# Attention and mixture-of-experts kernel: statistics and bf16 parts of the first two units kept apart, and a new order of the opening

## What was changed

Unit 1 has statistics tiles of its own (stats2, mv2, rs2) and writes its parts into a stretch of the tile prob. DVE takes the statistics of units 0 and 1, then their four norms, then the statistics of unit 2, and only then waits for the gate and makes the constants; PE no longer waits for those constants at its start. PE makes the keys of unit 0 before the transposes of unit 1, and transposes unit 2 before the memory read of unit 0. POOL takes the deviation and norms of unit 2, and then clears the sum rows, before it waits for any part of unit 1. SyncE loads x of unit 1 ahead of the weights and the shared expert's weights ahead of the stores; of unit 1 it stores head 0 alone, and ACT issues the seven other stores. All ks of head 0 are staged by SyncE (before, six copies by ACT). In the first block SyncE's load of x of the fourth unit stands behind the second head's staging and that of the fifth unit behind the third head's staging and row maxima; the statistics and norm of the fourth unit come seven places (of eight in a step) later.

```diff
--- before.py
+++ after.py
@@ -153,6 +153,10 @@
     def xT_of(a):
         return (xnT, xn2T)[a]
+    parts_in_prob = prob[:, 3].rearrange("p q t -> p (q t)").bitcast(BF16)[:, 0:(NQ + 1) * PARTS * UT]
+    FIRST_PARTS = [parts[:, :], parts_in_prob.rearrange("p (q s t) -> p q s t", q=NQ + 1, s=PARTS)]
+    FIRST_STATS = [(stats, mv, rs), (stats2, mv2, rs2), (stats, mv, rs)]
     identf, iota16, iotap, ebase, cnt, zero = (keep[k] for k in ("identf", "iota16", "iotap", "ebase", "cnt", "zero"))
     QK, XM, SUM, XN2, XS = (scratch[k] for k in ("QK", "XM", "SUM", "XN2", "XS"))
     X2 = SUM[0][0:T].rearrange("(u t p) d -> u t p d", t=2, p=P)
@@ -299,6 +303,13 @@
         return 0 if h == 0 else 1 if h < 4 else 2
+    def first_parts_to(a, h):
+        dst = QK[h // 4:h // 4 + 1, h % 4].rearrange("o q (s d) t -> (o d) (q s) t", d=DH)
+        return dst[:, :, a * UT:(a + 1) * UT]
+    def first_parts_of(a, h):
+        return FIRST_PARTS[a][h * DH:(h + 1) * DH].rearrange("p q s t -> p (q s) t")
     def runs(g, lo, hi):
         return lo <= g < hi if isinstance(g, int) else True
@@ -335,9 +346,6 @@
             kk = src[:, NQ].rearrange("o r t -> (o r) t")
             for to, n in ((0, 3), (3, 2), (5, 1)):
                 sp.dma_start(qs[to * DH:(to + n) * DH, k], q[0:n * DH]).then_inc(s_stage[k], 16)
-            if g == 0:
-                return
             for to, part in enumerate((0, 0, 0, 1, 1, 2)):
                 sp.dma_start(ks[to * DH:(to + 1) * DH, k], kk[part * DH:(part + 1) * DH]).then_inc(s_stage[k], 16)
@@ -369,12 +377,12 @@
                     stage_head(b, k, g)
                 if runs(g, 2, NG + 2):
                     max_rows(g - 2, (k + 2) % 4)
-                if k == 0 and b == 0:
+                if k == 1 and b == 0:
                     load_x(3)
                     store_xm(0)
                 if k == 0 and b >= 3:
                     store_x2(b - 3)
-                if k == 1:
+                if k == (2 if b == 0 else 1):
                     if b + 4 < NU:
                         load_x(b + 4)
                     if b + 1 < NU:
@@ -384,13 +392,11 @@
                     if b >= 3:
                         store_xn2(b - 3)
-        def store_split(a):
+        def store_split(a, heads):
             wait(s_parts, 2 * a + 2)
-            for h in range(NH):
-                dst = QK[bass.ds(2 * (a // 2) + h // 4, 1), h % 4].rearrange("o q (s d) t -> (o d) (q s) t", d=DH)
-                sp.dma_start(dst[:, :, bass.ds((a % 2) * UT, UT)],
-                             parts[h * DH:(h + 1) * DH].rearrange("p q s t -> p (q s) t")).then_inc(s_qkf[qk_of(h)], 16)
+            for h in heads:
+                sp.dma_start(first_parts_to(a, h), first_parts_of(a, h)).then_inc(s_qkf[qk_of(h)], 16)
         def chain(n):
@@ -404,9 +410,9 @@
                 store_xn2(NU - 1)
         load_x(0)
+        load_x(1)
         sp.dma_start(w_sb[:, :, D:D + P], wk).then_inc(s_w, 16)
         sp.dma_start(w_sb[:, :, 0:D], wq).then_inc(s_w, 16)
-        load_x(1)
         sp.dma_start(w_sb[:, :, D + P:], wv).then_inc(s_w, 16)
         sp.dma_start(mem_sb[:, 0:P], memory).then_inc(s_w, 16)
         sp.dma_start(mem_sb[:, P:P + 1], memory_norm).then_inc(s_w, 16)
@@ -414,11 +420,10 @@
         sp.dma_start(rw_sb[:], router_w).then_inc(s_eb, 16)
         sp.dma_start(eb_sb[:], e_bias.partition_broadcast(P)).then_inc(s_eb, 16)
         sp.dma_start(ebase[:], scratch["c_ebase"]).then_inc(s_eb, 16)
-        store_split(0)
-        store_split(1)
         for k in ("sgu", "sdn", "sdnr"):
             sp.dma_start(keep[k][:], shared[k]).then_inc(s_ws, 16)
+        store_split(0, range(NH))
+        store_split(1, (0,))
         for b in range(NB + 1):
             body(b)
         return chain
@@ -576,7 +581,9 @@
                                              None).then_inc(s_sct[c % 2], 16)
         def of_a(a):
-            return {-24: [lambda: rstd(a, mv, rs, s_mv, s_rst, s_rstd)], -23: [lambda: norm(a, 0), lambda: norm(a, 1)],
+            later = 7 if a == 3 else 0
+            return {-24 + later: [lambda: rstd(a, mv, rs, s_mv, s_rst, s_rstd)],
+                    -23 + later: [lambda: norm(a, 0), lambda: norm(a, 1)],
                     10: [lambda: split(a, 0)], 12: [lambda: elu(a, 1)], 16: [lambda: split(a, 1)],
                     18: [lambda: store_split(a)], 21: [lambda: elu(a, 0)], 31: [lambda: add_x(a)]}
@@ -594,14 +601,12 @@
                         stage_v(b, k, g)
                     at(8 * k + p)
-        for a in range(2):
-            rstd(a, mv, rs, s_mv, s_rst, s_rstd)
+        for a in range(3):
+            rstd(a, *FIRST_STATS[a][1:], s_mv, s_rst, s_rstd)
+        for t in range(2):
+            norm(2, t)
         elu(0, 1)
         elu(0, 0)
-        wait(s_parts, 4)
-        rstd(2, mv, rs, s_mv, s_rst, s_rstd)
-        for t in range(2):
-            norm(2, t)
         clear_sums()
         elu(1, 1)
         elu(1, 0)
@@ -757,45 +762,51 @@
         def front():
-            for a in range(2):
+            def xT_out(a):
                 for t in range(2):
                     copy_front(xT_of(a)[:, :, t * P:(t + 1) * P], BANK_OF_T[a][t].rearrange("p (c t) -> p c t", c=DC), s_xnTp,
                                2 * a + t + 1, s_xnT)
-            for a in range(2):
-                if a > 0:
-                    split_done(2 * a - 1)
+            def k_out(a):
                 copy_front(qf[:, NQ], BANK_OF_K[a][:, 0:UT], s_proj, 3 * a + 1, s_qf)
-                for n, j in enumerate((1, 0)):
-                    if a > 0:
-                        split_done(2 * a - 1 + n)
-                        act.wait_ge(s_rl, n + 1)
-                        act.sem_inc(s_acf, 1)
-                    copy_front(qf[:, 2 * j:2 * j + 2], BANK_OF_Q[a][j].rearrange("p (q t) -> p q t", q=2), s_proj,
-                               3 * a + 2 + n, s_qf)
-                    if a == 0:
-                        elu_of(0, j)
-                        relu_of(0, j)
+            def q_out(a, j):
+                copy_front(qf[:, 2 * j:2 * j + 2], BANK_OF_Q[a][j].rearrange("p (q t) -> p q t", q=2), s_proj,
+                           3 * a + 3 - j, s_qf)
+            xT_out(0)
+            k_out(0)
+            xT_out(1)
+            for j in (1, 0):
+                q_out(0, j)
+                elu_of(0, j)
+                relu_of(0, j)
+            split_done(1)
+            k_out(1)
+            for j in (1, 0):
+                split_done(2 - j)
+                act.wait_ge(s_rl, 2 - j)
+                act.sem_inc(s_acf, 1)
+                q_out(1, j)
             for a in range(2):
                 act.wait_ge(s_proj, 7 + a)
                 act.activation(v_all[:, 2 * a:2 * a + 2], BANK_OF_V[a][:, 0:UT].rearrange("p (t f) -> p t f", t=2), ACT.Copy,
                                scale=gate[:, 3:4]).then_inc(s_v, 1)
-            for j in (1, 0):
-                elu_of(1, j)
-            act.wait_ge(s_qkf[0], QK_DMAS[0] * 2)
-            act.sem_inc(s_acf, 1)
-            act.wait_ge(s_cst, 6)
-            act.sem_inc(s_acf, 1)
-            kk = QK[0:1, 0][:, NQ].rearrange("o r t -> (o r) t")
-            for to, part in enumerate((0, 0, 0, 1, 1, 2)):
-                act.dma_start(ks[to * DH:(to + 1) * DH, 0], kk[part * DH:(part + 1) * DH]).then_inc(s_stage[0], 16)
             unit2 = of_a(2)
             for p in (-12, -11):
                 for task in unit2[p]:
                     task()
+            split_done(4)
+            for h in range(1, NH):
+                act.dma_start(first_parts_to(1, h), first_parts_of(1, h)).then_inc(s_qkf[qk_of(h)], 16)
+            for j in (1, 0):
+                elu_of(1, j)
             for j in (1, 0):
                 relu_of(1, j)
             for task in unit2[-3]:
                 task()
+            act.wait_ge(s_qkf[2], QK_DMAS[2] * 2)
+            act.sem_inc(s_acf, 1)
         front()
         for b in range(NB + 1):
@@ -842,7 +853,8 @@
             def a_stats(t):
                 gated(s_x[a % 3], 16 * (a // 3) + 16)
-                stats_of(a, t, x_sb[:, a % 3, t], stats, mv, s_bn, s_mv)
+                st, mv_ = FIRST_STATS[a][0:2] if a < 2 else (stats, mv)
+                stats_of(a, t, x_sb[:, a % 3, t], st, mv_, s_bn, s_mv)
             def mem_out(n):
                 pieces = MEM_ROUNDS[n]
@@ -858,7 +870,8 @@
                                   rn[:, n % 2, 0:len(pieces)].unsqueeze(2).to_broadcast([P, len(pieces), P]),
                                   ALU.mult).then_inc(s_am, 1)
-            return {-27: [lambda: a_stats(0)], -26: [lambda: a_stats(1)],
+            later = 7 if a == 3 else 0
+            return {-27 + later: [lambda: a_stats(0)], -26 + later: [lambda: a_stats(1)],
                     23: [lambda: mem_out(0)], 28: [lambda: mem_out(1)], 30: [lambda: mem_out(2)]}
         def of_c(c):
@@ -972,13 +985,14 @@
                 gated(s_xnTp, 2 * a)
             gated(s_rstd, a + 1)
```

(54 more changed lines are left out.)

## The computation

```python
q = x @ Wq.T; k = x @ Wk.T; v = x @ Wv.T        # x here is the layer norm of the input
scores = einsum('bsqhd,bthd->bqhst', qh, kh) * scale   # 4 queries, 8 heads, 16 wide
a_dot = einsum('bqhst,bthd->bsqhd', softmax(scores), vh)
sigma_q = elu(q.reshape(b, s, N_QUERY, D_KV))
a_mem = sigma_q @ memory / (sigma_q @ memory_norm)
w = sigmoid(memory_weight)
x = x + a_dot * (1 - w) + a_mem * w
x = x + experts(layernorm(x))                   # 16 experts, top 4, and a shared one
```

## Where the time went without the edit

| what | value |
|---|---|
| median of 3 runs | 2004.46 us (2003.56 to 2005.9) |
| the profiled execution's own time | 2004.64 us |
| its span | 2002.7 us |
| PE busy | 1887.4 us (94%) |
| DVE, ACT, POOL busy | 1032.4, 984.1, 924.5 us |
| chain that ended last | PE 75%, DVE 11%, ACT 4%, DMA 4%, issue 3% |

### One profiled run, no edit

The page is one execution under the profiler, slowest core; times in us unless marked ns, Lnnn a source line. Parts: engine busy times, 40 slices in busy tenths (PEclk is TensorE's granted clock), DMA queues, the critical chain, the costliest instruction groups (busy, mean ns, idle before and its releaser), DMA issues.

```text
span 2002.7 us, 34938 instructions
## 1 busy us (share of the span) xinstructions
PE 1887.4 (94%) x9240; PEld 973.0 (49%) x9241; DVE 1032.4 (52%) x1989; ACT 984.1 (49%) x1919; POOL 924.5 (46%) x1131
## 2 busy tenths in 40 slices
PE   5689999999999999999999898999999999999996
PEld 4434454445444544454333354555555555555553
DVE  4557778777888778777887224221221212212212
ACT  2157766776677667776676542233233233332330
POOL 1524546766666666665633543233333333333342
PEclk9779999999999999999999999999999999999998
DMA  3532324434533353434432688677777777777779
GB/s 88 162 79 72 82 83 146 111 93 129 148 105 98 121 147 105 118 99 128 132 114 84 250 300 297 139 140 146 141 140 143 142 142 142 143 141 143 142 164 204
DMA packets 158486, 275.59 MB, mean 138 GB/s; under 512 B 28640, under 2 KB 64736, under 8 KB 155552
## 3 DMA queue, kind: packets, MB, share of 16 engines
q0 software_dynamic: 41392, 106.96, 26.1%
q1 hardware_dynamic: 111312, 148.86, 26.0%
q10 hardware_dynamic: 5664, 18.33, 2.5%
HBM read 143.55 MB, written 136.27 MB: 140 GB/s over the span
## 4 chain that ended last, share of the span: by engine, by line
PE 75%; DVE 11%; ACT 4%; DMA 4%; issue 3%; SPq 2%; POOL 1%; DVEq 0%; ACTq 0%; POOLq 0%
PE ps_gu L1864 21%; PE ps_pv L1183 10%; PE ps_exp L1170 8%; PE ps_max L1156 8%; PE ps_y L1883 7%; DVE mx L941 7%; PE ps_y L1887 4%; PE ps_x L1843 4%; PE ps_misc L1076 3%; ACT prob L702 2%; PE ps_misc L1125 1%; DMA out<-yt 1%; PE ps_misc L1090 1%; PE ps_misc L1047 1%; PE ps_misc L1064 1%
## 5 line engine op out<-in xcount | busy, mean ns | idle before, releaser
L941 DVE TENSOR_REDUCE mx<-ps_max 128x2 f32<-128x1024 f32 x512 | 618.1, 1220 | 193.2 <-PE ps_max L1156 178.7
L702 ACT ACTIVATE prob<-ps_exp 128x512 f32<-128x512 f32 x1024 | 585.1, 598 | 174.4 <-PE ps_exp L1170 154.7
L1170 PE MATMUL ps_exp<-qs,ks 98*128 98x512 bf16 x1024 | 395.7, 388 | 31.6 <-ACT prob L702 15.9
L1864 PE MATMUL ps_gu<-wts_sb,xT 128*128 x1152 | 402.7, 493 | 0.2
L1561 POOL DMA_INDIRECT out<-yt,idx x72 | 111.8, 1553 | 471.8 <-ACT yt L1635 465.2
L1156 PE MATMUL ps_max<-ks,qs 96*128 96x512 bf16 x1024 | 313.6, 388 | 8.6 <-DVE mx L941 5.8
L1738 DVE COPY hT<-ps_h 128x384 f32<-128x384 f32 x88 | 49.1, 557 | 472.9 <-PE ps_h L1873 472.9
L1864 PEld LDWEIGHTS ps_gu<-wts_sb,xT 128*128 128x128 f32 x1152 | 207.3, 190 | 169.7 <-issue 55.3
L1183 PE MATMUL ps_pv<-prob,vs 128*32 128x512 f32 x2048 | 249.2, 605 | 0.0
L1625 ACT ACTIVATE gs<-ps_gu 128x192 f32<-128x192 f32 x176 | 58.1, 330 | 377.1 <-PE ps_gu L1864 373.5
L1170 PEld LDWEIGHTS ps_exp<-qs,ks 98*128 98x128 bf16 x1024 | 100.1, 98 | 211.4 <-ACT prob L702 86.0
(11 more groups left out here) (187 smaller groups left out, 2154.1 us busy)
## 6 DMA issues: line engine op xcount, KB each, us to landing
xt<-rows_by_expert SPq DMA_DIRECT2D x144, 264.5 KB, 2.9
dnr_sb<-in_dnr SPq DMA_DIRECT2D x144, 128.0 KB, 2.6
qk_parts<-parts POOLq DMA_DIRECT2D x112, 120.0 KB, 3.5
qs<-qk_parts SPq DMA_DIRECT2D x64, 192.0 KB, 3.0
wts_sb<-in_wts ACTq DMA_DIRECT2D x12, 1024.0 KB, 7.9
x_sb<-in_x SPq DMA_DIRECT2D x16, 512.0 KB, 4.5
qs<-qk_parts SPq DMA_DIRECT2D x64, 128.0 KB, 3.0
x_plus_memory<-am SPq DMA_DIRECT2D x16, 512.0 KB, 5.2
```

The costliest lines, as they stand in the source:

```text
L702: act.activation(prob[:, s, q], ps_exp[:, q % 2], ACT.Exp, scale=SCALE).then_inc(s_exp, 1)
L941: dve.tensor_reduce(mx[:, k % 2, 4 * s + 2 * p:4 * s + 2 * p + 2], ps_max[:, p], AX_X, ALU.max).then_inc(s_maxd, 1)
L1170: pe.matmul(ps_exp[:, q % 2], ks[0:ROWS + MROWS, kk, s * P:(s + 1) * P], qs[0:ROWS + MROWS, kk, q], start=True, stop=True).then_inc(s_sc, 1)
L1864: mm = pe.matmul(ps_gu[:, i, 0:2 * I], xT[:, i, d], w, start=(d == 0), stop=(d == DC - 1))
```

## On the chip

New time over old: 0.9899, so faster.

| | median | runs | first scores (L1156, L1164 after) | first scores for the exponent (L1170, L1178 after) |
|---|---|---|---|---|
| before | 2004.81 us | 2003.56 to 2005.9 | 70.11 us | 108.60 us |
| after | 1983.13 us | 1982.43 to 1989.34 | 58.76 us | 86.39 us |

The ratio is 0.9899, 95% interval 0.9878 to 0.992: 21.7 us faster. The profiled execution of after is the longest of its four (1989.34 us, span 1987.3 us), so its opening is read here and not its end. "First scores" are those for the row maxima of head 0; "first scores for the exponent" are the same scores, computed again with the maxima subtracted.

A forecast was written before the change was run, and what follows sets the result against it. The prediction took PE to set the pace after the opening, so earlier first work shifts the rest: 17 + 10 = 27 us, less 2 for a new wait, so 2004.5 - 25 = 1979.5 us, range 1971 to 1990.

The forecast's parts named there:

- What the opening saves shifts the whole rest: After the opening PE sets the pace, busy 97.66 of 100 us, so time saved in the opening should shift everything after.
- The split of unit 1 comes about 12.5 us earlier, since the wait for the stores of unit 0 goes: Opening: about 6.5 us from earlier projections, plus the 5.82 us wait gone, about 12.5 us earlier in all.
- First scores about 17 us earlier, at 53: End of the opening: earlier split, storing and staging, less six ks copies, bring head 0's first scores from 70.11 to 53.
- the store of unit 1's parts: Opening, after unit 1's split: head 0 stored first and shared weights loaded before, saving about 4 us.
- 4.5 - 4 = 0.5: Staging of head 0: 4 to 5 us saved without the zeros beside it, 4 us lost to six ks copies on SyncE.
- The idle 11.73 us of PE before the exponent's scores go, worth 10: Before the first exponent's scores at 108.60: moving the load of x of the fifth unit removes some 10 us of idling.
- 2 us for a new wait in the first steps: First steps: 2 us taken off the 27 us gain for a new wait.
- The slower side of the prediction: Strongest way to slower: zeros beside both units' stores, ACT's late stores, later norm; 2010 us, chance of slower 0.03.
- the three things that it named there together: Zeros beside the stores, ACT's seven late stores and the fourth unit's later norm: 30 us lost against 25 gained.
- The second, ACT's seven stores holding up the heads: ACT's seven stores come so late that heads 1 to 3 wait; part of the 30 us loss, no size of its own.
- The third, the late norm: The later norm of the fourth unit stalls PE in the first block; part of the 30 us loss.
- 17 + 10 - 2 = 25: Whole gain in us: 17 at the first scores, 10 of PE's idling before the exponent's scores, less 2 for a new wait.

## Afterwards

### Why the prediction was right, and which term was mis-sized

The main cause of the measured 21.7 us is that TensorE (PE) gets to the attention sooner, by two shortenings of the opening that add within the intervals, and then goes on at the pace that it had. PE's 500th matmul starts 20.2 us earlier (136.41 instead of 156.65 us), and so does the 1200th. The opening alone (second unit with tiles of its own, gate behind the norms, the orders of stores and loads) took 1991.5 us, 13.6 less than before; the later loads of x, with the later norm of the fourth unit, took 1998.1 us alone, 7.1 less than before. No instruction of PE was saved: it has 9240 in both, busy 1887.4 us before and 1889.7 after.

How far the start of the 500th matmul follows the time, in all kernels that were run (us under the kernel before):

| kernel | at the 500th matmul | in the median time |
|---|---|---|
| changed | 20.2 | 21.7 |
| changed, later loads of x and later norm taken back | 14.5 | 13.6 |
| before, with the later loads and norm alone | 8.3 | 7.1 |
| changed, zeros behind the sum for unit 0 | 28.3 | 29.5 |
| changed, ACT's seven stores back on SyncE | 20.5 | 20.1 |
| changed, one tile for both units' parts | 14.6 | 14.8 |
| changed, gate and constants ahead of the norms | 19.5 | 15.9 |

- "What the opening saves shifts the whole rest" was right. The first scores for the exponent came 22.2 us earlier (108.60 to 86.39), the 500th matmul 20.2 us and the end 21.7 us.
- "The split of unit 1 comes about 12.5 us earlier, since the wait for the stores of unit 0 goes" was right: 13.6 us (45.97 to 32.42). With one tile for both units again that wait alone was 17.88 us and the kernel took 1990.0 us.
- "First scores about 17 us earlier, at 53" was mis-sized: 11.4 us, at 58.76. The step that failed is the store of unit 1's parts, from the split to the first issue of the staging. The prediction took the stores at their old price (2.9 us to landing before) and had this step 4 us shorter, since head 0 is stored first; it was 6.9 us longer (20.8 us from the split at 32.42 to the staging at 53.20, before 13.9). It counted the 3 MB of zeros only as taken away from the staging, and they now ran beside the stores: eight stores took 13.27 us to issue and each landed 10.0 us after its issue. With the zeros moved behind the sum for unit 0, the eight took 5.02 us and landed in 2.8, the step took 9.6 us, 4.4 less than before and so what had been forecast, and the kernel took 1975.6 us. The other terms came out a little better than forecast and hid a part of the miss: the split 1.1 us more, and the staging to the first scores, with the six ks copies in it, 4.6 us shorter (5.6 instead of 10.2) where 4.5 - 4 = 0.5 was forecast.
- That the first scores came at 52.8 us without the zeros beside the stores, the figure of the prediction, is in part luck: PE came to them there straight from the projections of the third unit and no longer waited for the staging, and the prediction has no such limit.
- "The idle 11.73 us of PE before the exponent's scores go, worth 10" was right: from the first scores to these it was 38.5 us before and 27.6 after, 10.9 less, with the same work of PE and the same granted clock (0.77 and 0.78). With the loads of x put back PE idled 7.87 us there and the kernel took 1991.5 us, 8.4 more than the changed one.
- "2 us for a new wait in the first steps" fits what the traces show. PE waits 2.87 us at 101.83 us for an elu of POOL, behind the late norm and eight store issues, and from the exponent's first scores to the 500th matmul it is 50.0 us after and 48.1 before. With the later norm and loads taken back this wait is gone and the stretch is 48.2 us. No run took the wait away alone.
- The slower side of the prediction named the zeros beside the stores. They do collide, but the price is 7.5 us in the total, where the prediction gave 30 to the three things that it named there together. The second, ACT's seven stores holding up the heads, did not come: with the seven on SyncE the kernel took 1985.1 us against 1983.1, no difference that these runs can tell. The third, the late norm, is the 2.87 us above.

The sum is then 11.35 + 10.86 = 22.2 us to the exponent's scores, less 2.0 to the 500th matmul, 20.2, where 17 + 10 - 2 = 25 was forecast.

The granted clock is no second cause up to the exponent's first scores, as the two figures above show. Behind them it differs. Behind the 11.73 us of idling PE ran in the kernel before at 0.51 of its clock, almost all at the 1.2 GHz level, and a matmul for the exponent took 0.61 us; behind the 2.87 us of after it took 0.63 for a while, and once the clock was back 0.38 in both. From 100 to 120 us, of before and then of after (granted clock third from the end):

```profile
100.00:120.00 20.00, 11.40 (x33) 3.10 (x37) 6.12 (x5) 7.34 (x14) 8.54 (x13) 0.51 0.58 149
...
100.00:120.00 20.00, 17.93 (x96) 8.41 (x97) 9.71 (x16) 8.45 (x17) 1.84 (x3) 0.83 0.19 52
```

No run tells what the clock alone is worth: the 2.0 us that were lost behind the exponent's first scores are the new wait and the clock of both kernels together.

On the queues, the Trainium skill (Trainium Kernel Development and Optimization, Key Constraints) says that transfers issued from the SP, ACT and POOL queues all run on the same 16 DMA engines and interleave, and that issuing from several engines saves only issue time. The runs agree: zeros on POOL's queue slowed the stores on SyncE's queue (10.0 against 2.8 us to landing) and on ACT's (6.0 against 3.2), and spreading eight stores over two queues moved the first scores by 0.3 us; head 0's store then landed 7.7 us after its issue and not 4.2.

### What to carry to other kernels

Where one engine sets the pace after an opening, look for the chain that hands it its first work and shorten that; what is saved there can then be carried on (here 20.2 us at the 500th matmul and still 20.2 at the 1200th). Before counting a transfer's old time in a new order, ask what large transfer now runs beside it, on whatever queue: a clearing that nothing needs for long belongs where the transfers beside it have slack. A queue that issues in order should not hold a wait for late work (here the sum for unit 1) ahead of an issue that the next step needs.

### What the runs showed of the hardware that was not expected

A large transfer on another queue slowed the issue of small ones too, not only their landing. Eight stores of 120 KB took SyncE 5.02 us to issue (0.63 each) with the zeros moved away, and 13.27 us (1.66 each) beside 3.5 MB of zeros on POOL's queue; ACT's seven took 4.39 us (0.63 each) and 11.11 us (1.59 each). The same was seen where the zeros ran beside the nine issues of head 2's staging: 11.0 us instead of 5.2. The engine that issues is held for that time, and what stands behind it on the same engine waits too: ACT's next elu started at 51.80 us in the changed kernel and at 44.28 us with the zeros later.
